# A 16-sequence audio tower on one core: kept keys in token order, sums of squares on four column tiles, a small product in front of the eight-bit ones, and new orders of work

## Chip, cores and metric

The kernel runs on 1 core of one Trainium2 chip. The time is device microseconds of one execution, the median of the runs given. Engines are named as in the profile: PE (TensorE), PEld (its weight loads), DVE (VectorE), ACT (ScalarE), POOL (GpSimd), SP (SyncE, which issues the DMAs).

## What is computed

16 sequences of 250 tokens with 256 features go through a token mixer (which makes 251 tokens), and then four residual blocks, each on the layer-normalised state. Cut to what matters:

```
h = token_mixer(x)                                    # 32-tap causal filter, two 256x256 products
h = h + attn0(layernorm(h))                           # 16 heads, causal; every fourth key is masked out
h = h + ffn(layernorm(h))                             # relu, hidden 1024, both factors of w2 rounded to 8 bits
h = h + attn1(layernorm(h))                           # 16 heads, softmax of -sqrt(|q|^2 + |k|^2 - 2 q.k)
h = h + moe(layernorm(h))                             # 8 experts' gate, one shared expert, capacity 100
```

In attn0 the mask keeps a key s for a query t when s <= t and s % 4 != 3, so 96 of each 128 keys are used. In attn1 the distance needs the sums of squares of every query and key in each head.

## The kernel before

One sequence is one unit of work, b = 0 to 15. It is cut into some 75 named stages. Each engine has a list in `PLAN` (lines 72 to 104) of pairs (stage, lag): in turn t the engine runs the stage for b = t - lag, in the order of the list. Three turns fill the pipeline, a loop makes 13 turns, three drain it. The lists are written out by hand; semaphores hold the engines together. A lag is only counted within one list: a list may be rotated, with the lags adjusted, without a change of the sequence that the engine runs.

The f layer is the token mixer, attn0 and the first half of its block, the ff stages are the feed-forward, the g layer is attn1 and the routing. The stages that matter here, with the lines by which the trace shows them:

- tok_s, tok_h: filter and projections (PE L839, L842, L782); DVE adds to f_h (L1119).
- f_t, g_t, f_u, g_u, f_t2, g_t2, f_n, g_n: transpositions on PE (L800, L971). ACT copies most of them out with L636; f_t (into f_yt, L653) and f_u (into f_ot, L731) are copied with a permutation: f_yt holds the tokens of each 128 sorted by token % 4, so that the 96 kept keys come first and the 32 dropped ones last, and f_ot is put back into token order.
- f_q, f_k, g_q, g_k, f_o, g_o, f_w, g_w: projections (PE L791, L782). q and k are split into a high half by ACT (L628) and a rest by DVE (L1145), which SP's DMAs stack into Q and K.
- f_a0 to f_a5: scores for the row maximum, reduced on DVE (L1168, L1173). f_b0 to f_b7: scores for the softmax (PE L936 to L939), exponentials on ACT (L700). Products with sorted_ident and the masks add the causal mask.
- g_a0 to g_a7: distances (PE L915), minimum on DVE (L1181, g_ext). g_b0 to g_b7: distances again (PE L956); on ACT the logarithm (L717, stage g_b), half of it exponentiated (L720, g_d); on DVE the shift by the nearest key, which PE spreads in g_c (L945), (L1193, g_d); on ACT the last exponential (L723, g_e).
- f_v0, f_v1, g_v0, g_v1: values, on four 32-column tiles of PE (L819).
- g_sq: sums of squares of the g layer's queries and keys. ACT squares q (g_sqq, L673), POOL adds up and squares k (g_p, L603, L605), PE sums over each head (L881) in two 32-column tiles, keys beside queries; ACT takes the high half (L677), DVE the rest (L1158), and SP stacks them into Q and K.
- ff_a0 to ff_a3 (PE L994, ACT L745) and ff_b (PE L1004, eight-bit): the feed-forward. DVE rounds it (ffo, L1224), and adds it to g_h (L1227), whose normalisation feeds g_t. PE's waits before ff_b's first product are followed by two bare semaphore increments.
- moe0, moe1 (PE L1012), route and count (PE L1019 to L1023, DVE L1231 to L1266).

PE's results go to seven PSUM banks: the scores f_a, f_b, g_a, g_b take two pairs in turn, in PE's order; f_v and g_v have a bank of their own; all others take three in turn. A stage waits until the stage that had its bank before it was read.

PE's list from tok_s, and from f_v1 on, is

```
tok_s f_b0 f_b1 g_c3 g_t f_b2 f_b3 g_c4 g_q g_b6 g_c5 g_k g_v0 g_b7 tok_h g_c6 f_b4 g_c7 f_v0 g_sq f_b5 f_b6 g_w
g_v1 f_b7 f_t g_a0 g_n0 g_a1 g_n1 f_v1 g_u g_a2 g_a3 f_n0 f_n1 g_o f_q g_a4 f_u f_k g_b0 g_a5 f_o g_b1 g_t2 g_a6
moe0 g_b2 g_a7 moe1 f_t2 g_b3 f_a0 ff_a0 count g_near f_a1 f_a2 ff_a1 f_a3 g_c0 ff_a2 g_c1 f_a4 ff_a3 g_c2 g_b4
f_a5 ff_b f_m g_b5 f_w
```

ACT's, from g_t: g_t f_b2 g_e3 g_d5 g_e4 g_sqq g_q g_e5 f_b3 g_k g_b6 g_v0 g_d6 g_b7 g_d7 f_b4 f_v0 g_sq g_e6 g_e7 tok_h, and later f_q g_o f_u f_k g_b0 g_d0 g_t2 g_b1 f_o g_b2. DVE's, from g_k: g_k tok_h g_d6 g_d7 g_sq, later g_w g_a0 g_n0 g_n1 g_a1 and g_o g_a4 f_q g_z g_a5 f_k f_o g_a6 f_z g_a7 moe0 moe1 g_m route f_a0 count, and before ff_b: f_a4 g_d1 g_d2 f_a5 ff_b.

## Time and profile before

| | |
|---|---|
| median of 3 runs | 1059.04 us (1056.91 to 1059.04) |
| profiled execution | 1061.19 us, span 1059.3 us |
| mean granted TensorE clock | 0.963 |
| PE busy | 972.9 us (92%), 8539 instructions |
| PEld | 781.0 us (74%) |
| DVE | 762.6 us (72%) |
| ACT | 730.5 us (69%) |
| POOL | 83.9 us (8%) |

The span runs from the first to the last instruction of the profiled execution. Its shares are averages over fill, 13 alike turns and drain. A busy PE is not PE at its peak: matmuls are pipelined, and the end of one lies beyond the start of the next. Where the time of a matmul matters, it is read from start to start. The turn that is looked at below begins with tok_s at 500.80 us.

### The profile page before, as it was taken

What the parts mean: (1) busy time and instruction counts of PE and PEld (TensorE: products, weight loads), DVE (VectorE), ACT (ScalarE), POOL (GpSimd) and SP (SyncE); (2) the same over time, 40 slices, a digit from 0 to 9 for tenths busy, and PEclk for the clock granted to TensorE, in tenths of its full rate; (3) what the DMA queues carried; (4) which work ended last, traced back from release to release, by engine and by line L of the source; (5) the groups of instructions that cost most, each with busy time, mean ns of one, the idle gap of its engine ahead of it and who ended that gap; (6) DMA issues with size and microseconds to landing.
All of it is one profiled execution on the core that took longest, in us unless ns stands there. A gap on an engine that the chain in (4) does not pass through costs nothing.

```text
span 1059.3 us, 24503 instructions
## 1 busy us (share of the span) xinstructions
PE 972.9 (92%) x8539; PEld 781.0 (74%) x8539; DVE 762.6 (72%) x1698; ACT 730.5 (69%) x1201; POOL 83.9 (8%) x92
## 2 busy tenths in 40 slices
PE   7778899999999999999999999999999999987644
PEld 4557687878788787878787887878787878765423
DVE  5344767869696878878696978788786969675552
ACT  1143586777969686877879696868778696957470
POOL 3000100000101010000001010100000010100000
PEclk8799999999999999999999999999999999998876
DMA  3730402122222104022222222040222221100200
...
DMA packets 45866, 40.67 MB, mean 38 GB/s; under 512 B 6642, under 2 KB 45580, under 8 KB 45836
## 3 DMA queue, kind: packets, MB, share of 16 engines
...
## 4 chain that ended last, share of the span: by engine, by line
PE 59%; DVE 16%; ACT 12%; issue 8%; DMA 2%; SPq 1%; DVEq 0%; ACTq 0%
PE bank L994 11%; PE bank L782 8%; PE bank L819 7%; PE bank L791 4%; PE pair L915 4%; PE bank L800 3%; ACT gpr L723 3%; PE bank L1004 3%; DVE g_ext L1181 3%; PE bank L971 2%; ACT fpr L700 2%; PE pair L956 2%; PE pair L903 2%; PE pair L936 2%; ACT gpr L720 2%
## 5 line engine op out<-in xcount | busy, mean ns | idle before, releaser
L1193 DVE SCALAR_TENSOR_TENSOR gpr<-gpr,bank 128x1004 f32<-128x1004 f32 x128 | 152.0, 1198 | 55.7 <-PE bank L945 42.0
L1181 DVE TENSOR_REDUCE g_ext<-pair 128x4 f32<-128x1004 f32 x128 | 152.8, 1195 | 13.1 <-PE pair L915 12.7
L723 ACT ACTIVATE gpr<-gpr 128x1004 f32<-128x1004 f32 x128 | 130.0, 1046 | 7.0 <-DVE gpr L1193 7.0
L717 ACT ACTIVATE gpr<-pair 128x1004 f32<-128x1004 f32 x128 | 129.4, 1011 | 7.6 <-PE pair L956 7.1
L720 ACT ACTIVATE gpr<-gpr 128x1004 f32<-128x1004 f32 x128 | 133.6, 1044 | 0.6
L994 PE MATMUL bank<-f_yt,w 128*128 128x251 f32 x512 | 123.8, 385 | 1.2 <-ACT h L745 0.7
L700 ACT ACTIVATE fpr<-pair 96x760 f32<-96x760 f32 x128 | 99.1, 800 | 8.5 <-PE pair L939 7.5
L994 PEld LDWEIGHTS bank<-f_yt,w 128*128 128x128 f32 x512 | 93.4, 192 | 10.7 <-ACT h L745 0.9
L745 ACT ACTIVATE h<-bank,col 128x251 fp8e4<-128x251 f32 x128 | 53.1, 467 | 56.7 <-PE bank L994 56.7
L915 PE MATMUL pair<-g_K,g_Q 128*128 128x251 f16 x512 | 75.6, 274 | 11.5 <-DVE g_ext L1181 6.4
L956 PE MATMUL pair<-g_Q,g_K 128*128 128x251 f16 x512 | 77.7, 275 | 4.5 <-ACT gpr L717 3.3
L936 PE MATMUL pair<-f_Q,f_K 128*96 128x254 f16 x256 | 71.1, 278 | 3.6 <-DMA f_Q<-nm 1.7
L819 PE MATMUL bank<-gpr,g_V 128*32 128x251 f32 (+1 forms) x1024 | 62.8, 385 | 9.6 <-ACT gpr L723 8.0
L1173 DVE TENSOR_REDUCE f_ext<-pair 128x4 f32<-128x768 f32 x64 | 59.7, 952 | 13.7 <-PE pair L904 13.7
L956 PEld LDWEIGHTS pair<-g_Q,g_K 128*128 128x128 f16 x512 | 49.2, 99 | 25.6 <-ACT fpr L700 7.8
L915 PEld LDWEIGHTS pair<-g_K,g_Q 128*128 128x128 f16 x512 | 47.4, 99 | 26.5 <-DVE g_ext L1181 15.0
L628 ACT ACTIVATE f_qh<-bank,col 128x254 f16<-128x254 f32 x32 | 13.4, 469 | 70.4 <-PE bank L791 70.4
L598 POOL TENSOR_TENSOR g_hb<-g_h,row_go 128x512 f32<-128x512 f32 x16 | 20.3, 1269 | 482.3 <-DVE res L1266 482.3
L819 PEld LDWEIGHTS bank<-gpr,g_V 128*32 128x32 f32 (+1 forms) x1024 | 30.9, 111 | 36.7 <-issue 12.5
L937 PE MATMUL pair<-mask_k,sorted_ident 128*96 128x128 bf16 x256 | 56.0, 219 | 0.0
L939 PE MATMUL pair<-mask_k,sorted_ident 128*96 128x126 bf16 x256 | 55.8, 218 | 0.0
L938 PE MATMUL pair<-f_Q,f_K 128*96 128x126 f16 x256 | 55.8, 218 | 0.0
...
## 6 DMA issues: line engine op xcount, KB each, us to landing
...
```

Source lines behind the costliest of these rows:

```text
L700: ac.activation(fpr[:, slot:slot + 2, :], sco.bank(stage)[0:KEPT, :, 0:TS + TS1], ACT.Exp, scale=HD ** -0.5).then_inc(sf.pr.sem, 1)
L717: ac.activation(slots, sco.bank(stage)[:, :, 0:2 * T], ACT.Ln).then_inc(g_log.sem, 1)
L720: ac.activation(slots, slots, ACT.Exp, scale=0.5).then_inc(g_dist.sem, 1)
L723: ac.activation(slots, slots, ACT.Exp, scale=-1.0).then_inc(sg.pr.sem, 1)
L782: mm = pe.matmul(dst[:, n * TP:(n + 1) * TP], lhs[:, m, n * P:(n + 1) * P], rhs[:, m, :], start=(m == 0), stop=(m == 1))
L819: mm = pe.matmul(*args, start=(m == 0), stop=(m == 1), tile_position=(0, 32 * c), skip_group_check=True)
L915: mm = pe.matmul(sco.bank(stage)[:, k, n * T:(n + 1) * T], g.Q[:, h, n * P:(n + 1) * P], g.K[:, h, 0:T], start=True, stop=True)
L936: pe.matmul(o[:, 0:TS], f.K[:, h, 0:KEPT], f.Q[:, h, 0:TS], start=True, stop=False, skip_group_check=True)
L956: mm = pe.matmul(sco.bank(stage)[:, n, k * T:(k + 1) * T], g.K[:, h, n * P:(n + 1) * P], g.Q[:, h, 0:T], start=True, stop=True)
L994: mm = pe.matmul(gen.bank(stage)[:, n * TP:n * TP + T], w1[:, m, (2 * k + n) * P:(2 * k + n + 1) * P], f.yt2[:, m, 0:T], start=(m == 0), s ...
L1181: ve.tensor_reduce(g.ext[:, :, 2 * n2:2 * n2 + 2].rearrange("p k j -> p j k"), sco.bank(stage)[:, :, 0:2 * T].rearrange("p h (k t) -> p h ...
L1193: ve.scalar_tensor_tensor(t, t, CLOSEST, shift[:, None, 0:2 * T].to_broadcast([P, 2, 2 * T]), ALU.max, ALU.subtract).then_inc(g_shift.sem, 1)
```

## The change

- f_yt's kept keys stand in token order (the 96 kept ones of each 128 one after the other, then the 32 dropped ones), and the copies into f_yt and f_ot are two ACTIVATEs each: one for the kept tokens, one for the dropped. sorted_ident and the masks are built to match, in two more steps of the set-up on POOL.
- g_sq puts the 251 tokens in two parts (126 and 125), on the four column tiles: 16 instructions on PE of half the length in place of 8. ACT and DVE read each half by an instruction of its own.
- Ahead of ff_b's products PE runs a small product (16 columns, of a tile of zeros, into the same bank), to which the waits belong; the two bare increments are gone.
- The lists of ACT, PE and DVE have new orders; all lists but SP's are rotated (POOL's becomes f_r 2, g_p 3, g_r 3).

The diff, without unchanged surroundings; of the lists the new ones are shown (the old PE list stands above):

```diff
@@ -50,6 +50,7 @@
 TS = P + TS1
+TOKEN_HALVES = ((0, 126), (126, T))
 ROWM = 3 * HD
@@ PLAN, the new orders @@
...
+    "scalar": [("g_near", 3), ("g_d3", 3), ("ff_a2", 2), ("g_b4", 3), ("g_e0", 3), ("ff_a3", 2), ("g_d4", 3),
+               ("g_e1", 3), ("f_m", 1), ("g_b5", 3), ("g_e2", 3), ("g_s", 2), ("tok_s", 0), ("f_b0", 1),
+               ("f_b1", 1), ("g_t", 2), ("g_e3", 3), ("f_b2", 1), ("g_e4", 3), ("f_b3", 1), ("g_q", 2),
+               ("g_d5", 3), ("g_sqq", 2), ("g_b6", 3), ("g_v0", 3), ("g_k", 2), ("g_d6", 3), ("g_b7", 3),
+               ("g_e5", 3), ("g_d7", 3), ("f_b4", 1), ("f_v0", 1), ("g_sq", 2), ("g_e6", 3), ("g_e7", 3),
+               ("tok_h", 0), ("f_b5", 1), ("f_b6", 1), ("g_v1", 3), ("f_b7", 1), ("f_t", 0), ("f_v1", 1),
+               ("g_u", 3), ("f_q", 0), ("g_o", 3), ("f_u", 1), ("g_b0", 2), ("f_k", 0), ("g_b1", 2), ("g_t2", 3),
+               ("f_o", 1), ("g_b2", 2), ("g_b3", 2), ("f_t2", 1), ("g_d0", 2), ("route", 3), ("g_d1", 2),
+               ("ff_a0", 1), ("g_m", 2), ("ff_a1", 1), ("g_d2", 2)],
+    "tensor": [("tok_s", 0), ("g_c3", 3), ("f_b0", 1), ("g_c4", 3), ("f_b1", 1), ("g_t", 2), ("f_b2", 1),
+               ("f_b3", 1), ("g_q", 2), ("g_c5", 3), ("g_b6", 3), ("g_v0", 3), ("g_k", 2), ("g_b7", 3),
+               ("g_c6", 3), ("tok_h", 0), ("f_b4", 1), ("g_c7", 3), ("f_v0", 1), ("g_sq", 2), ("f_b5", 1),
+               ("f_b6", 1), ("g_w", 2), ("g_v1", 3), ("f_b7", 1), ("f_t", 0), ("g_a0", 2), ("g_n0", 3),
+               ("g_a1", 2), ("g_n1", 3), ("f_v1", 1), ("g_u", 3), ("g_a2", 2), ("f_n0", 1), ("f_n1", 1),
+               ("g_o", 3), ("f_q", 0), ("g_a3", 2), ("f_u", 1), ("g_b0", 2), ("f_k", 0), ("f_o", 1), ("g_b1", 2),
+               ("g_a4", 2), ("g_t2", 3), ("g_b2", 2), ("moe0", 3), ("g_b3", 2), ("g_a5", 2), ("moe1", 3),
+               ("f_t2", 1), ("g_a6", 2), ("g_a7", 2), ("ff_a0", 1), ("f_a0", 0), ("count", 3), ("ff_a1", 1),
+               ("f_a1", 0), ("f_a2", 0), ("g_near", 2), ("ff_a2", 1), ("g_c0", 2), ("g_b4", 2), ("g_c1", 2),
+               ("f_a3", 0), ("ff_a3", 1), ("f_a4", 0), ("g_c2", 2), ("f_a5", 0), ("ff_b", 1), ("g_b5", 2),
+               ("f_m", 0), ("f_w", 0)],
+    "vector": [("f_a2", 1), ("g_d0", 3), ("f_a3", 1), ("g_d1", 3), ("f_a4", 1), ("f_a5", 1), ("g_d2", 3),
+               ("ff_b", 2), ("g_s", 2), ("f_w", 1), ("g_y", 2), ("g_d3", 3), ("g_d4", 3), ("g_d5", 3), ("g_q", 2),
+               ("g_k", 2), ("g_d6", 3), ("tok_h", 0), ("g_d7", 3), ("g_sq", 2), ("f_y", 0), ("g_w", 2),
+               ("g_n0", 3), ("g_n1", 3), ("g_a0", 2), ("g_a1", 2), ("f_n0", 1), ("f_n1", 1), ("g_a2", 2),
+               ("g_o", 3), ("g_a3", 2), ("f_q", 0), ("g_z", 3), ("f_k", 0), ("f_o", 1), ("g_a4", 2), ("f_z", 1),
+               ("g_a5", 2), ("moe0", 3), ("moe1", 3), ("g_a6", 2), ("route", 3), ("g_a7", 2), ("f_a0", 0),
+               ("g_m", 2), ("count", 3), ("f_a1", 0)],
@@ -346,7 +347,7 @@
         g_sqq, g_sqk = signal("g_squares_q", 1), signal("g_squares_k", 2)
-        g_nh, g_nl = signal("g_norm_high", 1), signal("g_norm_rest", 1)
+        g_nh, g_nl = signal("g_norm_high", 2), signal("g_norm_rest", 2)
         g_ext = signal("g_ext", NH // 2)
@@ -363,7 +364,7 @@
             "f_m": (f_nm, 1), "g_near": (g_n16, 1), "f_o": (sf.h2, 1), "g_o": (sg.h2, 1),
-            "f_t2": (sf.yt2, 1), "g_t2": (sg.yt2, 1), "ff_b": (f_h2b, 1), "g_sq": (g_nl, 1),
+            "f_t2": (sf.yt2, 1), "g_t2": (sg.yt2, 1), "ff_b": (f_h2b, 1), "g_sq": (g_nl, 2),
             "moe0": (m_z, 2), "moe1": (m_z, 4), "count": (m_r, 11), **{f"g_c{n}": (g_shift, n + 1) for n in range(8)},
@@ -375,7 +376,7 @@
-        SMALL = 24
+        SMALL = 26
         settles = sem("settles")
@@ -559,15 +560,16 @@
             settle()
-            for t, pattern in ((ident, [[-1, P]]), (sorted_ident, [[-1, 4], [-4, P // 4]])):
-                step(po.affine_select(out=t[:], in_=t[:], compare_op=ALU.not_equal, fill=1.0, base=0,
+            for t, base, pattern in ((ident[:], 0, [[-1, P]]), (sorted_ident[:, 0:KEPT], 0, [[-4, P // 4], [-1, 3]]),
+                                     (sorted_ident[:, KEPT:P], -3, [[-4, P // 4]])):
+                step(po.affine_select(out=t, in_=t, compare_op=ALU.not_equal, fill=1.0, base=base,
                                       pattern=pattern, channel_multiplier=1))
             step(po.affine_select(out=mask_q[:], in_=mask_q[:], compare_op=ALU.is_ge, fill=NEG, base=0,
-                                  pattern=[[-1, 3], [-4, P // 4]], channel_multiplier=1))
-            step(po.affine_select(out=mask_k[:], in_=mask_k[:], compare_op=ALU.is_ge, fill=NEG, base=0,
-                                  pattern=[[1, 4], [4, P // 4]], channel_multiplier=-1))
-
+                                  pattern=[[-4, P // 4], [-1, 3]], channel_multiplier=1))
+            for t, base, pattern in ((mask_k[:, 0:KEPT], 0, [[4, P // 4], [1, 3]]), (mask_k[:, KEPT:P], 3, [[4, P // 4]])):
+                step(po.affine_select(out=t, in_=t, compare_op=ALU.is_ge, fill=NEG, base=base,
+                                      pattern=pattern, channel_multiplier=-1))
             step(po.affine_select(out=tri[:], in_=tri[:], compare_op=ALU.is_ge, fill=0.0, base=0,
@@ -630,6 +632,16 @@
                 return bank[:, :].rearrange("p (k t) -> p k t", k=2)[:, :, 0:T]
+
+            def by_token(t):
+
+                blocks = t.rearrange("p (k s c) -> p k s c", c=4, s=P // 4)
+                return blocks[:, :, :, 0:3], blocks[:, :, :, 3]
+
+            def by_place(t):
+
+                blocks = t[:, :, :].rearrange("p k (n j) -> p (k n) j", n=2)
+                return blocks[:, :, 0:KEPT].rearrange("p k (s c) -> p k s c", c=3), blocks[:, :, KEPT:P]
@@ -650,8 +662,9 @@
                         await_result(ac, stage, b)
-                        ac.activation(f.yt[:].rearrange("p k (n c s) -> p (k n) s c", c=4, s=P // 4),
-                                      gen.bank(stage)[:, :].rearrange("p (k s c) -> p k s c", c=4, s=P // 4), ACT.Copy).then_inc(sf.yt.sem, 1)
+                        dst, src = by_place(f.yt), by_token(gen.bank(stage)[:, :])
+                        ac.activation(dst[0], src[0], ACT.Copy)
+                        ac.activation(dst[1], src[1], ACT.Copy).then_inc(sf.yt.sem, 1)
                 if stage == "f_q":
@@ -674,7 +687,9 @@
                     await_result(ac, stage, b)
-                    ac.activation(nh_[:, 0:T], gen.bank(stage)[0:64, 0:T], ACT.Copy, scale=nscale[:, 0:1]).then_inc(g_nh.sem, 1)
+                    for at, (lo, hi) in zip((0, 64), TOKEN_HALVES):
+                        ac.activation(nh_[:, lo:hi], gen.bank(stage)[at:at + 64, 0:hi - lo], ACT.Copy,
+                                      scale=nscale[:, 0:1]).then_inc(g_nh.sem, 1)
                 if stage == "f_m":
@@ -728,8 +743,9 @@
                         await_result(ac, stage, b)
-                        ac.activation(f.ot[:].rearrange("p k (n s c) -> p (k n) c s", c=4, s=P // 4),
-                                      gen.bank(stage)[:, :].rearrange("p (k c s) -> p k c s", c=4, s=P // 4), ACT.Copy).then_inc(sf.ot.sem, 1)
+                        dst, src = by_token(f.ot[:].rearrange("p k t -> p (k t)")), by_place(gen.bank(stage)[:, :].rearrange("p (k t) -> p k t", k=2))
+                        ac.activation(dst[0], src[0], ACT.Copy)
+                        ac.activation(dst[1], src[1], ACT.Copy).then_inc(sf.ot.sem, 1)
                 if stage in ("f_o", "g_o"):
@@ -877,10 +893,11 @@
                     for n in range(2):
-                        for k in range(2):
-                            mm = pe.matmul(bank[32 * k:32 * k + 32, 0:T], heads_of[:, n, :], sq[:, k, n, 0:T],
-                                           start=(n == 0), stop=(n == 1), tile_position=(0, 32 * k),
-                                           skip_group_check=True)
+                        for half, (lo, hi) in enumerate(TOKEN_HALVES):
+                            for k in range(2):
+                                at = 64 * half + 32 * k
+                                mm = pe.matmul(bank[at:at + 32, 0:hi - lo], heads_of[:, n, :], sq[:, k, n, lo:hi],
+                                               start=(n == 0), stop=(n == 1), tile_position=(0, at), skip_group_check=True)
                     mm.then_inc(result(stage)[0].sem, 1)
@@ -996,9 +1013,8 @@
                     pe.wait_ge(f_hid.sem, f_hid.at(b))
-                    settled(pe)
-                    bank_free(gen, turn, stage, it)
-                    settled(pe)
+                    bank_free(gen, turn, stage, it)
+                    pe.matmul(gen.bank(stage)[:, 0:16], spare[:, 0:P], spare[:, 0:16], start=True, stop=True)
                     for n in range(2):
@@ -1154,9 +1170,10 @@
                     await_result(ve, stage, b)
-                    ve.wait_ge(g_nh.sem, g_nh.at(b))
-                    ve.scalar_tensor_tensor(nl_[:, 0:T], gen.bank(stage)[0:64, 0:T], nscale[:, 0:1], nh_[:, 0:T], ALU.mult,
-                                            ALU.subtract).then_inc(g_nl.sem, 1)
+                    for n, (lo, hi) in enumerate(TOKEN_HALVES):
+                        ve.wait_ge(g_nh.sem, g_nh.at(b, n + 1))
+                        ve.scalar_tensor_tensor(nl_[:, lo:hi], gen.bank(stage)[64 * n:64 * n + 64, 0:hi - lo], nscale[:, 0:1],
+                                                nh_[:, lo:hi], ALU.mult, ALU.subtract).then_inc(g_nl.sem, 1)
                 if stage.startswith("f_a"):
```

## Rows read from the trace of the kernel before

**Rows 1.** The page, busy us, share of the span and instructions of each engine.

```profile
PE 972.9 (92%) x8539; PEld 781.0 (74%) x8539; DVE 762.6 (72%) x1698; ACT 730.5 (69%) x1201; POOL 83.9 (8%) x92
```

**Rows 2.** By stretches: length, busy us (instructions) per engine, PE clock, DMA share, GB/s.

```profile
500.80:559.18 58.38, 57.48 (x530) 47.21 (x529) 46.61 (x105) 45.41 (x76) 4.74 (x5) 1.00 0.22 36
...
734.33:792.71 58.38, 57.49 (x531) 47.20 (x530) 46.62 (x105) 45.44 (x76) 4.75 (x5) 1.00 0.22 36
...
502.50:521.30 18.80, 18.61 (x202) 14.11 (x204) 11.76 (x23) 18.62 (x30) 2.20 (x2) 1.00 0.34 43
...
162.40:955.50 793.10, 774.97 (x7130) 633.08 (x7129) 629.46 (x1413) 610.23 (x1007) 63.33 (x54) 1.00 0.21 36
```

**Rows 3.** Chain that ended last, the turn from 500.8: start us, us, what.

```profile
510.56 0.70 ACT fpr L700
...
539.22 1.11 DVE g_ext L1181
```

**Rows 4.** Timeline, DVE ahead of ffo: start, us, what, [idle before <- releaser].

```profile
552.87 2.30 DVE L1193 SCALAR_TENSOR_TENSOR gpr<-gpr,bank 128x1004 f32<-128x1004 f32 x2
...
555.09 0.95 DVE L1173 TENSOR_REDUCE f_ext<-pair 128x4 f32<-128x768 f32 x1
...
557.00 0.69 DVE L1224 TENSOR_TENSOR ffo<-bank,b2q 128x512 f16<-128x512 f32 x1 [0.97 <-PE bank L1004]
```

**Rows 5.** Timeline, ACT from g_t to g_e7.

```profile
504.12 0.60 ACT L636 ACTIVATE g_yt<-bank 128x512 f32<-128x512 f32 x1
...
510.44 0.81 ACT L700 ACTIVATE fpr<-pair 96x760 f32<-96x760 f32 x1
...
511.83 1.02 ACT L717 ACTIVATE gpr<-pair 128x1004 f32<-128x1004 f32 x1
...
512.72 0.61 ACT L707 ACTIVATE g_pv<-bank 128x502 f32<-128x502 f32 x1
...
517.09 0.49 ACT L677 ACTIVATE nh_<-bank,nscale 64x251 f16<-64x251 f32 x1
...
517.45 2.00 ACT L723 ACTIVATE gpr<-gpr 128x1004 f32<-128x1004 f32 x2
...
519.66 0.20 ACT L620 ACTIVATE f_inverse<-f_inverse 128x2 f32<-128x2 f32 x1
```

**Rows 6.** Timeline, PE, the first f_t.

```profile
23.41 0.66 PE L800 MATMUL bank<-ident,f_y 128*128 128x128 f32 x4 [0.73 <-DVE f_y L1107]
```

**Rows 7.** Timeline, ACT, the copy into f_ot.

```profile
533.12 1.08 ACT L731 ACTIVATE f_ot<-bank 128x512 f32<-128x512 f32 x1
```

**Rows 8.** Timeline, PE: g_sq, g_v1, from g_a5 to moe0, after count, into ff_b.

```profile
515.86 1.02 PE L881 MATMUL bank<-sq,heads_of 128*32 128x251 f32 x8
...
516.81 0.31 PE L936 MATMUL pair<-f_Q,f_K 128*96 128x254 f16 x1
...
519.82 1.91 PE L819 MATMUL bank<-gpr,g_V 128*32 128x251 f32 x32
...
534.71 0.59 PE L915 MATMUL pair<-g_K,g_Q 128*128 128x251 f16 x4
...
535.14 1.89 PE L782 MATMUL bank<-wf_o,f_ot 128*128 128x256 f32 x8
...
536.87 0.59 PE L956 MATMUL pair<-g_Q,g_K 128*128 128x251 f16 x4
...
538.72 1.15 PE L1012 MATMUL bank<-weg,g_yt 128*128 128x264 f32 x4 [0.39 <-ACT g_yt L636]
...
545.41 0.27 PE L926 MATMUL bank<-ident,near 128*16 128x128 f32 x1
...
554.67 0.21 PE L904 MATMUL pair<-mask_q,sorted_ident 128*128 128x96 bf16 x1
...
555.06 1.91 PE L1004 MATMUL bank<-w,h 128*128 128x256 fp8e4 x16 [0.18 <-issue]
```

**Rows 9.** Timeline, POOL, the second step on the keys of g_sq.

```profile
514.33 1.04 POOL L605 TENSOR_TENSOR sq<-sq 128x512 f32<-128x512 f32 x1
```

6 lines of the change are left out of this document (1 added, 5 removed), and 23 rows, old and new, of the table PLAN.

## The prediction

> **What bounds the kernel now.** I began with busy shares. PE is busy for 92% of the span and the next engine for 72% [rows 1], but an average doesn't say what a turn waits for. The table by stretches does better: one steady turn, from tok_s to the next tok_s, is 58.38 us long, and 774.97 of the 793.1 us between 162.4 and 955.5 are PE work [rows 2]. A turn four later has the same busy times to 0.03 us, so 793.1/58.38 = 13.6 turns, say 14, are alike, and what a turn gains counts 14 times. In the same table ACT is busy for 18.62 of the 18.80 us between 502.5 and 521.3: there PE isn't alone, and whatever ACT must end before PE goes on sets the pace.
>
> The chain of waits inside a turn shows the cycle [rows 3]. It leaves PE after the f_b products, runs on ACT until f_b3 is read at 511.25, returns to PE (g_b7), stays there to f_q, passes to DVE until g_ext is reduced at 540.33, and returns to PE to the end of ff_b. From there DVE carries it through ffo, which starts at 557.00 [rows 4], and the normalisation to g_t, whose eviction on ACT starts at 504.12 [rows 5]. So a turn is three legs: **leg 1**, g_t to g_v1 (ACT); **leg 2**, g_v1 to count (PE and DVE); **leg 3**, count to ffo (PE). I walk the new orders over these legs with the durations of the rows: a step takes as long as it does now, and starts when its engine and all it waits for are ready.
>
> **Parts that cost or give nothing.** The masks in more pieces are two more builds on GpSimd in the set-up. The first stage that waits for the set-up is f_t, at 23.41, and what ended its wait was DVE's f_y [rows 6]; in the steady turn the builds don't occur. The rotation of the lists changes where each loop begins, not who follows whom: written out over all batches, GpSimd's and SP's sequences are the same as before, so no DMA is moved past another. f_ot costs 1.08 us an eviction [rows 7]; f_yt is of the same kind and size, and the plain copy of as many elements takes 0.60 (g_t at 504.12) [rows 5]. Cut in two, the pieces cost between 0.6 and 1.08, plus the 0.2 of one more start (the shortest ACTIVATE, at 519.66 [rows 5]); I take 0.9. Nothing is waiting for either: f_o on PE starts at 535.14 [rows 8], 0.9 us after the present f_ot is there (533.12 and 1.08 [rows 7]). f_q, which reads f_yt, stands behind f_v1, the f_n and g_o on PE. Half a us more in either would still be covered, and ACT is busy for 45.41 of 58.38 us, with its idle time there [rows 2]. Value: 0, both ends.
>
> **Leg 1, sums of squares and ACT's order.** In the kernel before g_sq is 8 instructions in 0.95 us (515.86 to f_b5 at 516.81, about 0.1 of it the change of tile width) [rows 8]; they run two at a time, one pair per 0.21 us. On four column tiles there are 16 instructions of half the length, four at a time, as the 32 of f_v0 and g_v do: 4 rounds of 0.107, so PE gains 0.43. PE also loses its wait at g_b7 (0.27): f_b3 is read by 508.0 instead of 511.25, since after g_t's copy (504.12, 0.50 to the next start) only g_e3, f_b2 and g_e4 stand ahead of it (0.93 + 0.69 + 0.93), and then its own 0.80. And g_c4 slips in front of g_t, where PE waits for g_y anyway, worth 0.21. But none of it comes through. g_k on ACT is 0.43 later than now, because g_b6 and g_v0 move ahead of it (0.89 from start to start, and 0.47) and only g_e5 goes behind (0.93) [rows 5]; GpSimd's two steps after it, which end at 515.37 now [rows 9], end at 515.8, and PE, there at 515.86 - 0.27 - 0.21 = 515.38, waits. Then g_v1 needs g_e7, the last of ACT's dense stretch. That stretch holds the same instructions as before and one more: g_sq's eviction in two pieces. A whole one occupies ACT for 0.36 (517.09 to 517.45), the shortest small one lasts 0.20 [rows 5]: two pieces cost between 2 x 0.20 - 0.36 = +0.04 and +0.36 more than one; I take +0.20, the middle, as a piece has half the elements. g_e7 ends at 519.65 instead of 519.45, and g_v1 starts at 519.70 instead of 519.82 [rows 8]. Leg 1: **-0.12** (from -0.3 to +0.05).
>
> By the page "ScalarE: Activation LUTs" of the Trainium skill (section What ACT_TABLE_LOAD costs), an ACTIVATE with a pointer operand costs 280 ns and 0.833 ns an element, with about 93 ns of overlap; the whole eviction here took 0.49 us, as that gives for 251 columns. An estimate by it for two pieces is 0.20 more than for one.
>
> **Leg 2.** Stage by stage from g_v1, with 0.43 for a score stage (534.71 to 535.14) and 1.73 for a projection (535.14 to 536.87) [rows 8]. DVE begins with g_n0 and g_n1 and reduces g_a0 after them; by the walk that is done within 0.1 of PE's reaching g_a2, which needs its bank, so nothing is lost. g_a3 goes behind f_q, and g_a4 and g_a5 behind f_o: f_o starts at 535.14 - 2 x 0.43 - 0.04 = 534.24 (0.04 is what I let through from leg 1). Here the two pair banks take over: g_b1, g_a4, g_t2, g_b2, moe0, g_b3, g_a5. PE streams f_o to 535.97, g_b1 to 536.40, g_a4 to 536.83, g_t2 to 537.27. g_b2 must wait until ACT has read g_b1 (from 536.6, 1.0 us as at 511.83 [rows 5]: 537.6), moe0 until ACT has then copied g_t2 (0.6: 538.13, and 0.13 to PE as now), g_b3 until DVE has reduced g_a4, g_a5 until ACT has read g_b2 (539.55). For g_a4: from f_o's end on PE (537.03) to the end of that g_ext (540.33) [rows 3, 8] it is 3.30 now, 0.26 of it DVE's delay by f_kl, which the new order has out of the way; so 536.13 + 3.04 = 539.17. moe0 starts at 538.26, where it is 538.72 now with 0.39 of idle PE [rows 8], so the old wait is exchanged for three smaller ones (0.39, 0.15, 0.1). From g_a5 at 539.66 PE goes on with moe1 and f_t2 to 541.44; ACT's copy of f_t2 ends at 542.29, with g_a6 and g_a7 on PE meanwhile; ff_a0 starts at 542.36, and f_a0 and count end at 544.95. Now PE is through count at 545.41 [rows 8]. That is 0.46 earlier, 0.04 of it from leg 1: leg 2 is **-0.42**.
>
> **Leg 3.** From count to f_a5 PE has the same work and finds its banks free; it ends f_a5 at 554.29 instead of 554.72. Before ff_b PE now spends 0.34 beyond f_a5's last product (554.67 and 0.05 of streaming, to 555.06), 0.18 of it idle and put down to issue [rows 8]: two bare semaphore instructions behind the waits. The small product takes the waits instead: between 0.3 saved and nothing; I take 0.26. ff_b's result is then there at 556.3. But DVE's order changes as well: now g_d1 and g_d2 precede f_a5, and DVE is idle for 0.97 before ffo; after, it is f_a4, f_a5, g_d2, ffo. f_a4 arrives at 553.7, and two reductions and a shift (0.95 each less 0.08 of overlap, and 1.11) [rows 4] end at 556.57: ffo starts at 556.6 instead of 557.00. So of PE's lead 0.26 is lost to g_d2, that is the small product's gain is covered by it. Leg 3: **+0.06** against leg 2.
>
> Sum for a turn: -0.12 - 0.42 + 0.06 = -0.48 us. The fill (to 162.4) and the drain (from 955.5 [rows 2]) I take as unchanged, give or take 2 us: there engines wait for one another's results more than for their turn in a list. 14 x 0.48 = 6.7 us. The profiled execution took 1061.19 (span 1059.3 and 1.9 around it), which would become 1054.5; the median before is 1059.04, so the forecast is **1052.3 us**.
>
> **Rivals.**
> - PE alone is the bound. PE's work and waits shrink by 0.43 (g_sq), 0.27 (g_b7) and 0.26 (ff_b); if the new waits don't arise (g_d2 ahead of ffo, the three at the pair banks, together 0.26 + 0.3), a turn gains 0.48 + 0.56 = 1.04, and 14 turns 14.6: 1044.5 us. For it: PE is busy for 57.48 of 58.38 us. Against: ACT's stretch is full.
> - The gain stays behind the evictions. If the second piece of g_sq costs +0.36 and DVE's f_a4, f_a5, g_d2 start 0.3 later than I walked, leg 1 is +0.04 and leg 3 loses the rest: at most 0.1 a turn, 1057.6 to 1059. The page "TensorEngine Tiling (Array Packing)" of the Trainium skill (section PSUM Bottleneck) says that tiling speeds up TensorE and not the emptying of PSUM, which may become the bottleneck; by it this is what happens to g_sq.
> - Slower: the pair banks. g_b3 waits for DVE's reduction of g_a4, which by my walk ends at 539.17 against a PE that is there at 539.16. There is no slack: if DVE takes one more reduction first (1.11 [rows 3]), all behind it moves by 1.11, a turn is 0.63 longer, 1067.9 us. It decides from 539.6 on, 0.45 later than walked. For it: the chain already runs through DVE there.
> - It doesn't do what it says: the four tiles run one after another. g_sq is then 16 x 0.107 = 1.71, PE is at g_v1 0.8 later than now, a turn is 0.4 to 0.5 longer, 1065.5 us. Against: g_v and f_v run four at a time.
>
> **Chances.** Forecast 0.48 (its own range 1049 to 1056.8), PE alone 0.20, behind the evictions 0.16, pair banks 0.13, tiles in turn 0.03. About 0.2% is what a measurement of this kernel can tell from no change. Faster 0.68, within it 0.16, slower 0.16. The range takes in the first three, 1044 to 1061, and leaves out 0.16.
>
> **What would show it.** g_sq in 0.45 us, 16 instructions; PE idle before it, put down to DVE or GpSimd; g_v1 still right behind g_e7 on ACT; f_o's start to moe0 about 4.0 us (3.58 now); no idle PE before ff_b, and no idle DVE before ffo, with g_d2 just ahead of it; turns of 57.9 us. Wrong would be: turns of 58.4 or more with DVE named before g_b3, or turns near 57.3 with PE never waiting.

## The result and the profile after

The changed kernel takes **1054.83 us** (median of 20 runs, 1049.61 to 1058.86); the kernel before, measured beside it, 1057.86 us (20 runs). The ratio is 0.9972, 95% interval 0.996 to 0.9984: 3.0 us or 0.28% faster. The forecast was 6.7 us faster (1052.3, taken off the 1059.04 of three runs; off 1057.86 it would be 1051.2). Direction and range held; the gain was forecast more than twice too large.

The page's engine line and two steady turns of the kernel after (stretch, us, busy us and instructions of PE, PEld, DVE, ACT and POOL, PE clock, DMA share, GB/s), against [rows 1, 2]:

```profile
PE 970.8 (92%) x8681; PEld 781.4 (74%) x8683; DVE 765.8 (73%) x1714; ACT 723.6 (69%) x1249; POOL 85.1 (8%) x94
```

```profile
492.67:550.89 58.22, 57.52 (x539) 47.61 (x538) 46.83 (x106) 44.99 (x79) 4.74 (x5) 1.00 0.22 37
725.55:783.77 58.22, 57.52 (x540) 47.61 (x539) 46.84 (x106) 44.98 (x79) 4.75 (x5) 1.00 0.22 37
```

A steady turn is 58.22 us, 0.16 shorter than the 58.38 of [rows 2]; 0.48 was forecast. Over 13.6 turns that is 2.2 of the 3.0 us. The rest, 0.8 us, lies in the fill and the drain, which had been taken as unchanged; it is no more than the noise of the medians. PE's busy time in a turn hardly moved (57.48 to 57.52), so it does not show what a turn waits for.

The legs are read off the timelines of the turn that starts at 492.67 (start, us, what, idle before it and what ended that). ACT from g_t's eviction to g_e7, against [rows 5]:

```profile
496.21 0.60 ACT L648 ACTIVATE g_yt<-bank 128x512 f32<-128x512 f32 x1
...
509.17 0.79 ACT L691 ACTIVATE nh_<-bank,nscale 64x126 f16<-64x126 f32 x2
509.85 1.96 ACT L738 ACTIVATE gpr<-gpr 128x1004 f32<-128x1004 f32 x2
```

and PE, against [rows 8]: g_sq with the first instruction of f_b5, g_v1, f_o, g_t2, g_b2, moe0, g_b3, ff_a0, the last of count and what follows it, and f_a5's last product with the small product and ff_b:

```profile
507.99 0.63 PE L899 MATMUL bank<-sq,heads_of 128*32 128x126 f32 x16
508.55 0.31 PE L953 MATMUL pair<-f_Q,f_K 128*96 128x254 f16 x1
...
511.94 1.91 PE L835 MATMUL bank<-gpr,g_V 128*32 128x251 f32 x32 [0.31 <-ACT gpr L738]
...
526.40 1.89 PE L798 MATMUL bank<-wf_o,f_ot 128*128 128x256 f32 x8
...
528.99 0.60 PE L816 MATMUL bank<-ident,g_y 128*128 128x128 f32 x4
529.82 0.60 PE L973 MATMUL pair<-g_Q,g_K 128*128 128x251 f16 x4 [0.23 <-ACT gpr L732]
530.41 1.15 PE L1028 MATMUL bank<-weg,g_yt 128*128 128x264 f32 x4
531.40 0.59 PE L973 MATMUL pair<-g_Q,g_K 128*128 128x251 f16 x4
...
534.58 1.96 PE L1011 MATMUL bank<-f_yt,w 128*128 128x251 f32 x8
...
537.19 0.17 PE L1039 MATMUL bank<-oh,ones 123*128 123x8 bf16 x1
537.22 1.94 PE L1011 MATMUL bank<-f_yt,w 128*128 128x251 f32 x8
...
546.50 0.21 PE L921 MATMUL pair<-mask_q,sorted_ident 128*128 128x96 bf16 x1
546.55 0.17 PE L1017 MATMUL bank<-spare 128*128 128x16 bf16 x1
546.57 1.91 PE L1020 MATMUL bank<-w,h 128*128 128x256 fp8e4 x16
```

DVE ahead of ffo, against [rows 4]:

```profile
546.01 1.82 DVE L1190 TENSOR_REDUCE f_ext<-pair 128x4 f32<-128x768 f32 x2 [0.22 <-PE pair L921]
547.75 1.19 DVE L1210 SCALAR_TENSOR_TENSOR gpr<-gpr,bank 128x1004 f32<-128x1004 f32 x1
548.86 0.69 DVE L1241 TENSOR_TENSOR ffo<-bank,b2q 128x512 f16<-128x512 f32 x1
```

| stretch | before | after | measured | forecast |
|---|---|---|---|---|
| leg 1, g_t's eviction to g_v1 (496.21, 511.94) | 15.70 | 15.73 | +0.03 | -0.12 |
| leg 2, g_v1 to count (511.94, 537.22) | 25.59 | 25.28 | -0.31 | -0.42 |
| leg 3, count to ffo (537.22, 548.86) | 11.59 | 11.64 | +0.05 | +0.06 |
| ffo to the next g_t's eviction (548.86, 554.43) | 5.50 | 5.57 | +0.07 | 0 |
| turn | 58.38 | 58.22 | -0.16 | -0.48 |

(554.43 is 496.21 and a turn; the sums of "before" are the times of [rows 4, 5, 8], each against the next.)

What to see: g_sq on PE went from 0.95 us to 0.56 (507.99 to 508.55), but g_v1 now waits 0.31 for g_e7 on ACT, where in [rows 8] it waits for nothing. On ACT the eviction of g_sq went from 0.36 start to start [rows 5] to 0.68 (509.17 to 509.85). And DVE has no idle time left before ffo: g_d2 stands there until 548.94, and ff_b's last product ends at 548.48 (546.57 and 1.91).

### The profile page after: what moved, and what is told of

Read it like the earlier page. It is cut to its first block, busy times and chain, and to the rows that moved or that the text cites. A ratio compares the mean times of both kernels' runs of the same rounds, so it can differ in the third digit from the quotient of the medians.

```text
span 1051.0 us, 24803 instructions
## 1 busy us (share of the span) xinstructions
PE 970.8 (92%) x8681; PEld 781.4 (74%) x8683; DVE 765.8 (73%) x1714; ACT 723.6 (69%) x1249; POOL 85.1 (8%) x94
## 4 chain that ended last, share of the span: by engine, by line
PE 63%; ACT 21%; DVE 6%; issue 6%; DMA 2%; SPq 1%; ACTq 0%; POOL 0%; DVEq 0%
PE bank L1011 11%; PE bank L798 9%; PE bank L807 6%; PE bank L835 6%; ACT gpr L738 5%; PE pair L932 4%; ACT gpr L735 4%; PE pair L973 4%; ACT gpr L732 4%; PE bank L816 3%; PE bank L1028 3%; PE bank L988 3%; PE bank L1020 3%; ACT fpr L715 2%; PE pair L920 2%
```

## Experiments

Two numbers are given for each: the **turn**, from one profiled execution (in the steady stretch turns agree to 0.05 us), and the **median** with its ratio to runs of the kernel before that were made beside it (their medians are 1057.4 to 1057.9). "Outside" is the median less 13.6 turns, that is fill, drain and start. It carries the noise of the medians, about 1 us.

| kernel | turn | median (runs) | ratio, 95% interval | outside |
|---|---|---|---|---|
| before | 58.38 | 1057.86 (20) | 1 | 263.9 |
| after | 58.22 | 1054.83 (20) | 0.9972, 0.996 to 0.9984 | 263.0 |
| new orders alone (e1) | 58.23 | 1059.52 (10) | 1.0014, 1.0002 to 1.0026 | 267.6 |
| the other parts alone (e2) | 58.20 | 1051.07 (4) | 0.9943, 0.9926 to 0.9961 | 259.6 |
| after, sums on two tiles (e10) | 58.25 | 1057.66 (12) | 1.0, 0.9986 to 1.0014 | 265.5 |
| after, high half on DVE (e4) | 57.84 | 1050.45 (6) | 0.9927, 0.9908 to 0.9946 | 263.8 |
| e2, high half on DVE (e9) | 58.15 | 1051.87 (6) | 0.9945, 0.9928 to 0.9962 | 261.0 |
| after, bare waits (e5) | 58.22 | 1057.37 (12) | 0.9997, 0.9981 to 1.0013 | 265.6 |
| e4, shifts earlier (e11) | 57.54 | 1046.88 (6) | 0.9888, 0.9867 to 0.9909 | 264.3 |
| e11, bare waits (e14) | 57.67 | 1049.04 (6) | 0.9911, 0.9889 to 0.9934 | 264.7 |
| e4, last turn rearranged (e12) | 57.85 | 1050.09 (6) | 0.9927, 0.9909 to 0.9944 | 263.3 |

### Orders and parts apart

The kernel before with the new lists and nothing else:

```diff
-    "gpsimd": [("g_p", 2), ("g_r", 2), ("f_r", 0)],
-    "scalar": [("g_m", 3), ("ff_a0", 2), ("g_d2", 3), ("g_near", 3), ("ff_a1", 2), ("g_d3", 3), ("g_e0", 3),
...
+    "gpsimd": [("f_r", 2), ("g_p", 3), ("g_r", 3)],
+    "scalar": [("g_near", 3), ("g_d3", 3), ("ff_a2", 2), ("g_b4", 3), ("g_e0", 3), ("ff_a3", 2), ("g_d4", 3),
...
```

> The kernel before with the new lists alone: two column tiles and one eviction for g_sq, the copies of f_yt and f_ot in one piece, bare increments before ff_b. Theory (the turn is held by ACT up to g_e7 and by DVE's g_d2 ahead of ffo): PE's 0.43 us more in g_sq uses up the 0.38 that it waits before g_v1 in the changed kernel, ACT's stretch is 0.3 shorter, and the 0.3 more before ff_b is covered by g_d2 (0.35 of cover), so the turn is 58.2 us, as with all parts (58.22), give or take 0.1. Rival (the parts bring the gain, the orders nothing): 58.38 as before or longer.

The turn is 58.23 as expected, but the median is 1059.52, slower than before: outside the steady turns the new orders cost some 4 us.

The change with the old lists:

```diff
-    "gpsimd": [("f_r", 2), ("g_p", 3), ("g_r", 3)],
...
+    "gpsimd": [("g_p", 2), ("g_r", 2), ("f_r", 0)],
...
```

> The changed kernel with the old lists: four tiles, copies in two pieces and the small product stay. Theory: in the old order DVE was idle for 0.97 us before ffo, so the 0.3 that the small product saves comes through there, and leg 1 loses up to 0.1 by the second eviction of g_sq: a turn of 58.1 to 58.2 us. Rival (only the orders count): 58.38 us.

The turn is 58.20, as expected. So orders alone give 0.15, parts alone 0.18 and both together 0.16: the gains don't add up. The stretches of one turn of each, read at the same marks, show why:

| stretch | before | orders alone (e1) | parts alone (e2) | after |
|---|---|---|---|---|
| leg 1 | 15.70 | 15.75 | 15.73 | 15.73 |
| leg 2 | 25.59 | 25.28 | 25.58 | 25.28 |
| leg 3 | 11.59 | 11.64 | 11.38 | 11.64 |
| ffo to the next g_t's eviction | 5.50 | 5.56 | 5.50 | 5.57 |

The gain in leg 2 is the new orders'. The parts gain 0.21 in leg 3, but only with the old lists: with the new ones g_d2 stands ahead of ffo and covers it. Leg 1 is longer by 0.03 to 0.05 in all three. In e2 as in the change PE waits at g_v1 for g_e7. The timeline of e2 on PE:

```profile
513.83 1.91 PE L835 MATMUL bank<-gpr,g_V 128*32 128x251 f32 x32 [0.38 <-ACT gpr L738]
```

The median, 1051.07, is below that of the change: the parts save some 4 us outside the steady turns (267.6 - 263.0 = 4.6 with the new lists, 263.9 - 259.6 = 4.3 with the old ones), and the new lists give as much back. A part of these differences may be the clock's: the mean granted clock is 0.962 over the runs of e1, 0.964 for the change and 0.968 for the four runs of e2.

### Leg 1: what the four tiles are worth

The change with its sums of squares as before, on two tiles with one eviction:

```diff
-                    for at, (lo, hi) in zip((0, 64), TOKEN_HALVES):
...
+                    ac.activation(nh_[:, 0:T], gen.bank(stage)[0:64, 0:T], ACT.Copy, scale=nscale[:, 0:1]).then_inc(g_nh.sem, 1)
...
-                        for half, (lo, hi) in enumerate(TOKEN_HALVES):
...
+                        for k in range(2):
+                            mm = pe.matmul(bank[32 * k:32 * k + 32, 0:T], heads_of[:, n, :], sq[:, k, n, 0:T],
...
```

> The changed kernel with g_sq as before: two column tiles, one eviction on ACT, one rest on DVE. Theory (ACT holds leg 1): PE loses 0.43 us but waited for 0.38 before g_v1, ACT gains 0.3; the turn is 58.2 us, within 0.1 of the changed kernel's 58.22, so the four tiles are worth nothing with two evictions. Rival (PE holds the turn): 58.22 + 0.43 = 58.65 us.

The turn is 58.25 (one execution took 1057.94). The four tiles save 0.4 us of PE and give 0.03: they are paid for on ACT. As its total surprised, it was timed:

> The kernel of e3_two_tiles once more (the change with its sums of squares on two column tiles as before), now timed, for the total: its one execution took 1057.9 where the change has 1054.8, with a turn only 0.03 longer (0.4 us in all). If the sums of squares on four tiles are worth the rest outside the steady turns, the median is 1057 to 1059; if that one execution was only at a lower granted clock in its fill and drain, 1054.5 to 1056.

The median is 1057.66: 2.8 us, of which the turns explain 0.4. Some 2.5 us of what the four tiles save lie outside the steady turns (265.5 - 263.0); the mean granted clock of the runs, 0.963 to 0.964 for both kernels, doesn't explain them.

Now the high part of g_sq's eviction leaves ACT for DVE, and SP waits for the high and the low part one by one; all else is as in the change:

```diff
-                    for at, (lo, hi) in zip((0, 64), TOKEN_HALVES):
-                        ac.activation(nh_[:, lo:hi], gen.bank(stage)[at:at + 64, 0:hi - lo], ACT.Copy,
-                                      scale=nscale[:, 0:1]).then_inc(g_nh.sem, 1)
...
+                    for n, (lo, hi) in enumerate(TOKEN_HALVES):
+                        ve.tensor_scalar(nh_[:, lo:hi], gen.bank(stage)[64 * n:64 * n + 64, 0:hi - lo], nscale[:, 0:1], None,
+                                         ALU.mult).then_inc(g_nh.sem, 1)
```

> The changed kernel with g_sq's high half made by DVE instead of ACT (two more instructions of about 0.3 us in a gap of 1.9 on DVE, two fewer of together 0.68 on ACT); SP's two pairs of DMAs each wait for their own half. Theory (ACT holds leg 1): g_e7 ends 0.68 earlier, and g_v1 starts when PE is there, 0.37 earlier: a turn of 57.85 us, about 5 us less in all. Rival (another wait holds leg 1, the squares on GpSimd or g_c6's bank): 58.2 us.

The turn falls to 57.84. ACT and PE of e4:

```profile
506.70 2.02 ACT L731 ACTIVATE gpr<-gpr 128x1004 f32<-128x1004 f32 x2
```

```profile
509.10 1.91 PE L828 MATMUL bank<-gpr,g_V 128*32 128x251 f32 x32
```

g_e7 ends at 508.72, g_v1 starts at 509.10 and waits for nothing. So the wait of leg 1, 0.38 a turn, is shown to be ACT's stretch with g_sq's eviction in it. It is the whole eviction that leaves ACT here, 0.68, not the second piece alone. By the Trainium skill, "TensorEngine Tiling (Array Packing)", section PSUM Bottleneck, tiling speeds up TensorE and not the emptying of PSUM, which may become the bottleneck. The trace agrees: g_sq is 0.39 shorter on PE, and the turn gains 0.03 by it while ACT empties its bank (58.25 to 58.22); with ACT out of it the turn falls to 57.84.

The same edit on e2, that is with the lists of before:

```diff
-               ("f_v0", 1), ("g_sq", 2), ("g_e6", 3), ("g_e7", 3), ("tok_h", 0), ("f_b5", 1), ("f_b6", 1),
+               ("f_v0", 1), ("g_e6", 3), ("g_e7", 3), ("tok_h", 0), ("f_b5", 1), ("f_b6", 1),
...
```

> The three parts without the new orders, and with the first half of g_sq's eviction (two pieces of 0.39 us on ScalarE) done by VectorE ahead of its own half: the version that the runs so far point to. Theory: with the old orders g_v1 waits 0.54 for g_e7 on ScalarE; 0.68 us less on ScalarE ahead of g_e7 takes that away as it did with the new orders (58.22 to 57.84), so the turn is 57.7 to 57.9, and as the old orders spend 3 to 4 us less outside the steady turns, the median is 1044.5 to 1048.5, under the change (1054.8) and under e4_high_on_dve (1050.45). Rival: VectorE, which is busy for longer stretches in the old order around g_sq, delays g_q, g_k or g_w by the 0.8 us that it takes on, the turn stays at 58.1 to 58.2, and the median at 1050 to 1052.

The rival came: 58.15. A new wait took the place of the old one, on PE before g_a0:

```profile
519.11 0.60 PE L925 MATMUL pair<-g_K,g_Q 128*128 128x251 f16 x4 [0.23 <-DMA g_K<-nl_]
```

DVE is later with the rest of g_sq, so SP's transfer into g_K is. The new lists don't meet it. They are worth 0.31 a turn once ACT is out of the way (58.15 - 57.84), where they showed 0.15 alone.

### Leg 3: what the small product is worth, and what covers it

The change with the two bare increments in place of the small product:

```diff
-                    bank_free(gen, turn, stage, it)
-                    pe.matmul(gen.bank(stage)[:, 0:16], spare[:, 0:P], spare[:, 0:16], start=True, stop=True)
+                    settled(pe)
+                    bank_free(gen, turn, stage, it)
+                    settled(pe)
```

> The changed kernel with the two bare semaphore instructions back in front of ff_b in place of the small product; nothing else. It asks what the small product gives, inside a steady turn and outside it. Theory 1 (the step of leg 3): in a steady turn the shift g_d2 on VectorE ends after ff_b's result and covers what the small product saves, so the turn stays at 58.22 to 58.25 us. Theory 2: the small product shows in the turn, 58.45 to 58.55. For the total: if the 4.7 us between the kernel with the new orders alone (1059.5) and the change (1054.8), whose turns are equal, come from the small product in the fill and the drain, this run is at 1057 to 1060; if they come from the sums of squares or the copies, at 1054.5 to 1056.

Theory 1: 58.22, no difference in a steady turn. The PE timeline of e5 shows what the two instructions cost there:

```profile
549.29 0.21 PE L921 MATMUL pair<-mask_q,sorted_ident 128*128 128x96 bf16 x1
549.50 1.91 PE L1021 MATMUL bank<-w,h 128*128 128x256 fp8e4 x16
```

0.21 between the starts, and 0.07 with the small product: it saves 0.14, not 0.26, and DVE covers it. With the old lists it saves more: from 0.39 [rows 8] to 0.17 in e2. What differs is ACT's last eviction of ff_a3 (h), which ff_b reads. ACT before, ACT after, and ACT and PE of e2:

```profile
553.84 0.83 ACT L745 ACTIVATE h<-bank,col 128x251 fp8e4<-128x251 f32 x2 [1.28 <-PE bank L994]
...
545.58 0.83 ACT L761 ACTIVATE h<-bank,col 128x251 fp8e4<-128x251 f32 x2 [0.69 <-PE bank L1011]
...
547.85 0.83 ACT L761 ACTIVATE h<-bank,col 128x251 fp8e4<-128x251 f32 x2 [1.28 <-PE bank L1011]
548.68 0.21 PE L921 MATMUL pair<-mask_q,sorted_ident 128*128 128x96 bf16 x1
...
548.85 1.91 PE L1020 MATMUL bank<-w,h 128*128 128x256 fp8e4 x16
```

With the old lists the eviction ends just when f_a5's last product starts (554.67 before, 548.68 in e2), with the new ones 0.09 earlier (546.41 against 546.50). With the small product ff_b's first product starts 0.16 to 0.17 after the eviction's end in both (546.57, 548.85), which points to the eviction, and not f_a5, as what ends its wait. And e1, with the bare increments and the new lists, has about the 0.21 of e5 (551.24 to 551.44), so the 0.39 of the kernel before was not all the price of the two increments.

The median of e5 is 2.5 us higher all the same. With the 2.5 of the four tiles that is the 4.6 by which the parts shortened the time outside the turns, within the noise.

The cover itself, first by making g_d2 short. This leaves out the shift of heads 4 and 5 but for 16 of its 502 columns; the exponential behind it takes another factor, on as many columns:

```diff
-                        ac.activation(slots, slots, ACT.Exp, scale=-1.0).then_inc(sg.pr.sem, 1)
+                        ac.activation(slots, slots, ACT.Exp, scale=-1e-4 if n2 == 2 else -1.0).then_inc(sg.pr.sem, 1)
...
+                    cols = 16 if n2 == 2 else 2 * T
+                    t = t[:, :, 0:cols]
```

> The changed kernel with the shift g_d2 on VectorE done on 16 of its 502 columns, which leaves out the shift of heads 4 and 5 before their exponential. It asks whether VectorE's f_a5, g_d2 and ffo set the end of leg 3. Theory: g_d2 ends 0.46 after ff_b's result now, so ffo starts with ff_b's result and the turn is 57.75 to 57.95 (g_d2's end at 557.07 becomes ff_b's result at 556.61, less what is late next). Rival: the next turn's start is set by PE's own order (g_c and f_b products ahead of g_t), and the turn stays at 58.1 to 58.25.

The turn is 57.87 (one execution took 1049.36), and DVE is idle before ffo until PE has ff_b:

```profile
545.36 0.18 DVE L1212 SCALAR_TENSOR_TENSOR gpr<-gpr,bank 128x32 f32<-128x32 f32 x1
546.12 0.69 DVE L1243 TENSOR_TENSOR ffo<-bank,b2q 128x512 f16<-128x512 f32 x1 [0.59 <-PE bank L1020]
```

So g_d2 ahead of ffo costs the change 0.35 a turn. The same with all work done, on e4:

```diff
-               ("f_a3", 0), ("ff_a3", 1), ("f_a4", 0), ("g_c2", 2), ("f_a5", 0), ("ff_b", 1), ("g_b5", 2),
+               ("f_a3", 0), ("ff_a3", 1), ("g_c2", 2), ("f_a4", 0), ("f_a5", 0), ("ff_b", 1), ("g_b5", 2),
...
-    "vector": [("f_a2", 1), ("g_d0", 3), ("f_a3", 1), ("g_d1", 3), ("f_a4", 1), ("f_a5", 1), ("g_d2", 3),
+    "vector": [("f_a2", 1), ("g_d0", 3), ("g_d1", 3), ("f_a3", 1), ("g_d2", 3), ("f_a4", 1), ("f_a5", 1),
```

> e4_high_on_dve with one step moved: g_c2 goes ahead of f_a4 on TensorE, and g_d1 and g_d2 ahead of f_a3 and f_a4 on VectorE, so that no shift stands between f_a5 and ffo. All work is done. Theory (the step of leg 3, tested without leaving work out): VectorE's f_a4, f_a5 and g_d2 end about 0.4 after ff_b's result and set ffo; with the shifts in the 0.17 and 0.22 in which VectorE waits for f_a3 and f_a4, ffo starts at ff_b's result, and the turn goes from 57.84 to 57.4 to 57.6, the median from 1050.5 to 1045 to 1047. Rival: f_a5 on TensorE now waits for f_a3's bank, which VectorE empties 0.9 to 1.1 later than before; the turn is 57.8 to 58.3.

The turn is 57.54 and the median 1046.88, the fastest of all: 1.1% under before, more than three times the gain of the change. DVE fills the gaps it had with the shifts and goes from f_a5 to ffo:

```profile
541.25 2.31 DVE L1206 SCALAR_TENSOR_TENSOR gpr<-gpr,bank 128x1004 f32<-128x1004 f32 x2
543.48 0.95 DVE L1181 TENSOR_REDUCE f_ext<-pair 128x8 f32<-128x768 f32 x1
544.59 1.20 DVE L1206 SCALAR_TENSOR_TENSOR gpr<-gpr,bank 128x1004 f32<-128x1004 f32 x1 [0.16 <-PE bank L955]
545.71 1.81 DVE L1186 TENSOR_REDUCE f_ext<-pair 128x4 f32<-128x768 f32 x2
547.44 0.68 DVE L1237 TENSOR_TENSOR ffo<-bank,b2q 128x512 f16<-128x512 f32 x1
```

There the bare waits were put back:

> e11_gd2_early with the two bare semaphore instructions back in front of ff_b. In e5_bare_waits PE's gap from f_a5's last product to ff_b's first was 0.21 us (549.29 to 549.50), with the small product it is 0.07 (546.50 to 546.57 in the change), so the small product is worth 0.14 and not the 0.26 forecast, and there g_d2 covered it. In e11_gd2_early f_a5's reduction and ff_b's result are within 0.1 us of one another, so the cover is gone. Theory: the turn goes from 57.54 to 57.6 to 57.7. Rival: VectorE still sets ffo by itself, and the turn stays at 57.54. For the total: the small product was worth 2.5 us outside the steady turns in the change (1057.4 against 1054.8 at equal turns); if that is a matter of the fill and drain and not of that kernel's lists, this run is 1.5 to 3 us above e11_gd2_early beyond its steady turns, 1049 to 1052.

The turn is 57.67: without its cover the small product is worth 0.13 a turn. Beyond the turns it gave 0.4 us here (264.7 - 264.3), below the 1.5 to 3 expected and the 2.6 of e5 (265.6 - 263.0). With medians of six runs that may be noise; what it saves outside the turns stays uncertain.

### The copies

```diff
                         ac.activation(dst[0], src[0], ACT.Copy)
+                        ac.activation(again_t[:].rearrange("p k (s c) -> p k s c", c=3), src[0], ACT.Copy)
...
+                        ac.activation(again_u[:].rearrange("p k (s c) -> p k s c", c=3), src[0], ACT.Copy)
```

> The changed kernel with the larger piece of each split copy (f_yt in f_t, f_ot in f_u) done a second time into a scratch tile, so about 0.5 us more on ScalarE at each. It asks whether these copies are off the path, as the prediction had them at no value. Theory: the turn stays at 58.20 to 58.26. Rival: ScalarE's dense stretch is longer than read and takes up a part of it; the turn is 58.5 to 59.2.

The turn is 58.21 (one execution took 1053.99). Half a us more at each copy costs nothing: they are off the path, as read.

### Outside the steady turns

The single profiles tell where the new lists cost: from f_h's last step to the end three kernels with the old lists take 193.0 us in the mean (190.5 to 195.4), eleven with the new ones 196.1 (194.3 to 200.1); from its first step to its fifth, 200.3 and 199.8. So it is the drain. Three pairs of kernels differ in their lists alone; in each cell the old lists stand first, in us from the start of f_h's last step:

| pair | to the guard g_m on DVE | to near's last step on ACT | to the end | mean granted clock of the drain |
|---|---|---|---|---|
| before, e1 | 144.18, 149.01 | 146.14, 150.61 | 195.4, 200.1 | 0.87, 0.85 |
| e2, after | 139.66, 143.89 | 141.62, 145.49 | 190.5, 195.0 | 0.89, 0.86 |
| e9, e4 | 142.60, 144.96 | 144.57, 146.56 | 193.2, 196.1 | 0.86, 0.86 |

The drain is longer by 4.7, 4.5 and 2.8 us, and nearly all of it (4.8, 4.2, 2.4) is there by the guard. In two of the pairs the granted clock is lower too, so a part may be the clock's; in the third it is not, and 2.8 remain, from one execution of each kernel.

In the last batch the new lists bring the guard g_m behind route. In one unrolled turn of the drain the lists of e4 were rearranged:

```diff
+LAST_TURN = {
+    "tensor": ["g_a4", "g_a5", "g_a6", "g_a7", "g_t2", "moe0", "moe1", "g_b2", "g_near", "g_b3", "g_c0", "count"],
+    "scalar": ["g_b0", "g_b1", "g_t2", "g_d0", "g_m", "g_b2", "g_b3", "g_d1", "route", "g_d2"],
+    "vector": ["g_a4", "g_a5", "g_a6", "g_a7", "g_m", "moe0", "moe1", "route", "count"],
...
+    if turn == B + 1 and eng in LAST_TURN:
+        moved = iter(LAST_TURN[eng])
+        here = [next(moved) if s in LAST_TURN[eng] else s for s in here]
```

> e4_high_on_dve with its lists unchanged in the loop, and rearranged in one unrolled turn of the drain alone: there the last batch's g_a4 to g_a7 go ahead of the products of g_t2, moe0 and moe1 on TensorE, and their reductions and the guard g_m ahead of moe0, moe1, route and count on VectorE (g_m ahead of g_b2 and route on ScalarE). It asks where the 3.5 us lie that the new orders cost outside the steady turns. Theory: in the last batch the new lists bring g_a7's reduction behind route, and the guard 3.3 us later after moe0 than in the lists before (999.83 - 992.50 = 7.33 against 996.50 - 992.47 = 4.03); all that is left hangs on it. The guard then comes 3 to 5 us earlier after the end of f_h's last step, the end of the run 1.5 to 3.5 us earlier, median 1047 to 1049 against 1050.45, with a turn of 57.84 still. Rival: the drain's length goes by ScalarE's exponentials (g_b4 to g_e7) or by the granted clock; the end stays within 1 us of e4_high_on_dve.

The guard came as early as the theory said, and the end hardly moved: median 1050.09 against 1050.45. The guard on DVE and near's steps on ACT, of e12:

```profile
992.87 0.18 DVE L1210 TENSOR_SCALAR g_ext<-g_ext 128x32 f32<-128x32 f32 x1
```

```profile
993.24 0.22 ACT L704 ACTIVATE near<-g_ext 128x32 f32<-128x32 f32 x1
...
995.04 1.91 ACT L736 ACTIVATE gpr<-pair 128x1004 f32<-128x1004 f32 x2 [1.32 <-PE pair L977]
...
998.80 0.36 ACT L710 ACTIVATE near<-bank 16x256 f16<-16x256 f32 x1
```

and of e4:

```profile
996.17 0.18 DVE L1199 TENSOR_SCALAR g_ext<-g_ext 128x32 f32<-128x32 f32 x1
```

```profile
997.77 0.36 ACT L699 ACTIVATE near<-bank 16x256 f16<-16x256 f32 x1
```

f_h's last step is at 852.61 in e12 and at 851.21 in e4, so the guard is 4.7 us earlier after it (140.26 against 144.96), but near's last step on ACT only 0.4 (146.19 against 146.56): in ACT's list it stands behind g_b2, g_b3, g_d1 and g_d2, which in the rearranged turn start late, after a wait for PE. So the run doesn't decide whether the guard's place is what the new lists cost: what hangs on the guard came no earlier. That a rearrangement which also brings near's last step forward would shorten the drain was not tried, and which place in the lists costs it its 3 to 4 us stays open.

## Why the prediction came out as it did

- **Steady turn as the place, three legs, 13.6 turns: held.** The turns carry 2.2 of the 3.0 us. Of the 0.32 that a turn gained less than forecast, 0.15 are in leg 1, 0.11 in leg 2 and 0.07 after ffo; leg 3 gives 0.01 back.
- **The sum.** The walk lets 0.04 of leg 1 through to f_o and ends with ffo 0.40 earlier than before (556.6 against 557.00); the sum counts the whole 0.12 and says 0.48. By the walk itself it is 14 x 0.40 = 5.6 us. That the total lies in the range all the same is in part luck: the range is 8 us wide, and the forecast started from a median of three that lies 1.2 above that of twenty. At 0.16 a turn the mechanism is between the forecast and the rival "behind the evictions".
- **Leg 1, the step that failed.** "I take +0.20, the middle, as a piece has half the elements": it was +0.32 (0.68 start to start against 0.36), near the upper bound of +0.36. The pieces last 0.395 and 0.366, together 0.76 of the pair's 0.79, so the second starts only after the first has ended, where other ACTIVATEs here start about 0.1 before that (509.85 is 0.11 before the end of the pair, 509.17 + 0.79). By the Trainium skill, "ScalarE: Activation LUTs", section What ACT_TABLE_LOAD costs, back-to-back ACTIVATEs overlap by about 93 ns; by an estimate from its figures two pieces of 0.385 would take 0.19 more than one. The durations agree to 0.02 and the overlap doesn't, and here the measurement decides. Why the two don't overlap stays open. g_v1 also started 0.13 after g_e7's end (511.81, 511.94), for which the walk had 0.05 (519.65, 519.70), though no row of before showed PE waiting there. +0.12 and +0.08 are 0.20; the rest of the stretch ran 0.05 faster than walked. That makes +0.03, the +0.04 of the rival "behind the evictions".
- **Leg 2: mechanism right, size 0.11 short.** Two of the three new waits came as walked: from g_t2's start (528.99) to g_b2's is 0.83, where a transposition takes 0.43, so g_b2 waits 0.40 (0.39 forecast); from there to moe0 0.59, so 0.16 (0.15 forecast). The third (0.1, ahead of g_a5) didn't arise, as moe0 took 0.99 to g_b3 where the walk had 0.90. From g_v1 to moe0 the walk gave 18.48, and 18.47 was measured (530.41 - 511.94). The 0.11 was lost after f_t2: 0.06 to ff_a0, 0.05 over ff_a0, f_a0 and count. The reduction of g_a4 on DVE, on which the rival "pair banks" hung, ended 19.37 after g_v1's start (19.39 walked), 0.09 before g_b3 started (531.40):

```profile
530.13 1.18 DVE L1198 TENSOR_REDUCE g_ext<-pair 128x4 f32<-128x1004 f32 x1
```

- **PE idle before g_sq: failed.** GpSimd's squares came as walked, 0.43 later after g_t's eviction (11.68 against 11.25). But PE was not early: f_v0, right before g_sq, starts 10.42 after that eviction in both kernels, for the lead of 0.48 forecast from g_b7 and g_c4 was gone at g_c6, which starts when DVE has ended g_ql (503.76). After, then f_v0 before:

```profile
502.90 0.86 DVE L1161 SCALAR_TENSOR_TENSOR g_ql<-bank,col,g_qh 128x251 f16<-128x251 f32 x2
503.82 0.39 PE L962 MATMUL bank<-near,head_row 128*128 128x251 f16 x2
506.63 1.50 PE L835 MATMUL bank<-fpr,f_V 96*32 96x254 f32 x32
506.85 1.04 POOL L607 TENSOR_TENSOR sq<-sq 128x512 f32<-128x512 f32 x1
...
514.54 1.50 PE L819 MATMUL bank<-fpr,f_V 96*32 96x254 f32 x32
```

It changed nothing in the total, as ACT ended the leg.

- **Leg 3: +0.05 for +0.06.** That g_d2 covers the small product is shown by e5, e7 and, with the cover gone, e14. The small product's own 0.26 was 0.14, as part of the gap that it was read from was the wait for ACT's eviction of ff_a3, which the new lists already shorten.
- **ffo to g_t, taken as unchanged: +0.07.** g_c4 now stands ahead of g_t on PE, and g_t starts 0.13 after g_y where it started 0.06 after it. It comes with the new lists (5.56 in e1, 5.50 in e2); that g_c4 is the cause was not tried.
- **Fill and drain "unchanged": the sum held within its 2 us (-0.8), the reason didn't.** The new lists cost about 4 us there, in the drain, and the parts saved about as much; that the two cancelled is luck. A turn in a list matters there too. That the waits which the parts shorten have less cover there is likely, but was not tried.
- **PE alone (1044.5)** would have needed ACT's and DVE's covers gone. e11 takes both away, and reaches 1046.9.
